# Splitting the source values of a new layer on VectorE instead of GpSimd, in a nine-layer graph attention network

## The edit

The five small instructions of `split_sources` are issued by DVE rather than by POOL, with the same operands and the same chain of semaphores. In the encoder they stand behind all maxima of the chunk in question; in the slots they stand behind the mask and the maxima of slot 59, 76, 92, 111 (chunks 0 to 3 of the next layer) and 11 (chunk 4 of the present one).

```diff
@@ block.gpsimd @@
-                def split_sources(k, c):
-
-                    f = chunk_number(k, c)
-                    al_s = al[:, k % 2, tile_range(c), 0]
-                    cols = lambda n: src_cols[:, :, PIECES + n]
-                    pool.wait_ge(al_ready, f + 1)
-                    if f:
-
-                        pool.wait_ge(src_turned, f)
-                    nc.gpsimd.tensor_tensor(cols(0), al_s, nothing[:, :], ALU.add).then_inc(src_step, 1)
...
-                for c in range(CHUNKS):
-                    split_sources(0, c)
                 for l in range(LAYERS):
                     last_layer = l == LAYERS - 1
                     if l:
                         divide(l - 1, CHUNKS - 1)
-                        split_sources(l, CHUNKS - 1)
...
-                    for c in range(PARTED):
-                        if not last_layer:
-                            split_sources(l + 1, c)
                     for c in range(PARTED, CHUNKS - 1):
                         divide(l, c)
-                        if not last_layer:
-                            split_sources(l + 1, c)
@@ block.vector @@
+                def split_sources(k, c):
+
+                    f = chunk_number(k, c)
+                    al_s = al[:, k % 2, tile_range(c), 0]
+                    cols = lambda n: src_cols[:, :, PIECES + n]
+                    dve.wait_ge(al_ready, f + 1)
+                    if f:
+
+                        dve.wait_ge(src_turned, f)
+                    nc.vector.tensor_tensor(cols(0), al_s, nothing[:, :], ALU.add).then_inc(src_step, 1)
+                    dve.wait_ge(src_step, 4 * f + 1)
+                    nc.vector.tensor_tensor(src_rest[:, :], al_s, cols(0), ALU.subtract).then_inc(src_step, 1)
+                    dve.wait_ge(src_step, 4 * f + 2)
+                    nc.vector.tensor_tensor(cols(1), src_rest[:, :], nothing[:, :], ALU.add).then_inc(src_step, 1)
+                    dve.wait_ge(src_step, 4 * f + 3)
+                    nc.vector.tensor_tensor(src_rest[:, :], src_rest[:, :], cols(1), ALU.subtract).then_inc(src_step, 1)
+                    dve.wait_ge(src_step, 4 * f + 4)
+                    nc.vector.tensor_tensor(cols(2), src_rest[:, :], nothing[:, :], ALU.add).then_inc(src_cols_ready, 1)
+
...
                         if slot < 0 and t // PER == c:
                             take_max(0, m)
+                    split_sources(0, c)
...
+                    for c in range(CHUNKS):
+                        k = l + 1 if c < CHUNKS - 1 else l
+                        if slot == SPLITS[c] and 0 < k < LAYERS:
+                            split_sources(k, c)
...
+SPLITS = (59, 76, 92, 111, 11)
```

## What the kernel has to compute

```python
def _gat_conv(x, src, dst, W, a_src, a_dst, b, n):
    h = x @ W
    al_s = h @ a_src
    al_d = h @ a_dst
    e = jax.nn.leaky_relu(al_s[src] + al_d[dst], NEG_SLOPE)
    m = jax.ops.segment_max(e, dst, num_segments=n)
    ex = jnp.exp(e - m[dst])
    denom = jax.ops.segment_sum(ex, dst, num_segments=n)
    alpha = ex / (denom[dst] + EPS)
    out = jax.ops.segment_sum(alpha[:, None] * h[src], dst, num_segments=n)
    return out + b

# in the network, with h = relu(layernorm(x)):
h = jax.nn.relu(h @ enc_W[0] + enc_b[0])
h = jax.nn.relu(h @ enc_W[1] + enc_b[1])
h = h @ enc_W[2] + enc_b[2]
for i in range(9):
    h = jax.nn.relu(_gat_conv(h, src, dst, conv_W[i], conv_att_src[i], conv_att_dst[i], conv_b[i], n))
# three decoder layers and a sigmoid follow; the result is added to x
```

## The kernel as it stood

| what | value |
|---|---|
| time, median of 3 runs | 2717.54 us (2714.88 to 2719.81) |
| the profiled execution, its own time | 2716.48 us |
| the profiled execution, its span | 2714.7 us |
| PE busy | 2185.3 us (80%) |
| DVE busy | 2135.0 us (79%), 3659 instructions |
| ACT busy | 2003.7 us (74%) |
| POOL busy | 248.0 us (9%), 334 instructions |
| chain that ended last, by engine | PE 35%; DVE 27%; issue 12%; ACT 10%; POOL 2% |
| PE waiting at L1784 for L1543 of POOL, whole span | 32.7 us in 17 waits, longest 7.2 us |
| the split of one chunk on POOL | 5 instructions of 125x5 elements, 45 splits in all |

### Its profile

The page is one execution under the profiler, slowest core; times in us unless marked ns, Lnnn a source line. Parts: engine busy times, 40 slices in busy tenths (PEclk is TensorE's granted clock), DMA queues, the critical chain, the costliest instruction groups (busy, mean ns, idle before and its releaser), DMA issues.

```text
span 2714.7 us, 44620 instructions
## 1 busy us (share of the span) xinstructions
PE 2185.3 (80%) x16033; PEld 1899.2 (70%) x16033; DVE 2135.0 (79%) x3659; ACT 2003.7 (74%) x2777; POOL 248.0 (9%) x334
## 2 busy tenths in 40 slices
PE   0677745888888888888898888888888888888997
PEld 0444423778877777778787778777777787777885
DVE  3999944898788778888887888888788888878642
ACT  0799923767878777787787778778778778777884
POOL 0000012011001001000110011010001101000100
PEclk9999966989999999999999999999999999999997
DMA  3000010000000000000000000000000000000000
GB/s 112 0 0 0 0 28 2 1 1 1 2 1 1 1 2 1 1 1 2 1 1 2 1 1 1 2 1 1 2 1 1 1 2 1 1 1 8 11 20 16
DMA packets 19304, 15.98 MB, mean 6 GB/s; under 512 B 3763, under 2 KB 18712, under 8 KB 19032
## 3 DMA queue, kind: packets, MB, share of 16 engines
q1 hardware_dynamic: 19016, 13.08, 1.7%
q0 software_dynamic: 96, 0.32, 0.0%
HBM read 11.56 MB, written 6.00 MB: 6 GB/s over the span
## 4 chain that ended last, share of the span: by engine, by line
PE 35%; DVE 27%; issue 12%; ACT 10%; POOL 2%; DMA 0%; SPq 0%; DVEq 0%; POOLq 0%; ACTq 0%
PE psum L1878 22%; DVE ring L1697 11%; DVE largest L1649 11%; PE psum L1859 6%; ACT ring L2062 3%; ACT psum L2055 3%; PE psum L1769 2%; DVE peak L1658 2%; PE psum L1760 1%; PE psum L1829 1%; PE psum L1754 1%; ACT held_sums L2079 1%; ACT dst_rows L2031 1%; POOL src_rest L1541 0%; ACT drop_row L2036 0%
## 5 line engine op out<-in xcount | busy, mean ns | idle before, releaser
L1878 PE MATMUL psum<-hidden,ring 125*125 125x129 f32 x11250 | 1526.4, 283 | 51.4 <-ACT held_sums L2079 47.2
L1878 PEld LDWEIGHTS psum<-hidden,ring 125*125 125x125 f32 x11250 | 1371.2, 193 | 128.9 <-issue 65.3
L1697 DVE SCALAR_TENSOR_TENSOR ring<-psum,counts 125x625 f32<-125x625 f32 x1125 | 896.1, 804 | 403.5 <-PE psum L1859 397.8
L2055 ACT ACTIVATE psum<-drop_row,al_drop 125x625 f32<-125x625 f32 x1125 | 869.9, 784 | 453.6 <-DVE ring L1697 451.2
L1649 DVE SCALAR_TENSOR_TENSOR largest<-counts,al_tiny,largest 125x625 f32<-125x625 int8 (+1 forms) x738 | 875.2, 1186 | 31.7 <-ACT al_tiny L1992 30.2
L2062 ACT ACTIVATE ring<-ring 125x1250 f32<-125x1250 f32 x563 | 693.4, 1232 | 0.9 <-DVE ring L1697 0.8
L1859 PE MATMUL psum<-dst_rows,src_rows 125*125 125x512 bf16 x2250 | 506.1, 307 | 156.7 <-ACT psum L2055 153.6
L1859 PEld LDWEIGHTS psum<-dst_rows,src_rows 125*125 125x125 bf16 x2250 | 265.7, 138 | 203.0 <-ACT psum L2055 161.0
L393 PE MATMUL psum<-code_hot,lane_hot 128*125 128x500 bf16 x628 | 199.1, 441 | 67.3 <-DVE code_hot L339 67.3
L393 PEld LDWEIGHTS psum<-code_hot,lane_hot 128*125 128x125 bf16 x628 | 120.7, 192 | 145.4 <-DVE code_hot L339 112.8
L429 ACT ACTIVATE counts<-sums 125x500 int16 (+2 forms) x157 | 169.7, 1081 | 17.6
(11 more groups left out here) (151 smaller groups left out, 1030.6 us busy)
## 6 DMA issues: line engine op xcount, KB each, us to landing
windows_d<-packed_d SPq DMA_DIRECT2D x1, 4084.0 KB
hidden<-in_x SPq DMA_DIRECT2D x10, 312.5 KB
out<-hidden SPq DMA_DIRECT2D x5, 312.5 KB
all_firsts<-firsts_d SPq DMA_DIRECT2D x1, 664.1 KB
weights<-in_L_gnn_conv_W SPq DMA_DIRECT2D x1, 576.0 KB, 6.8
att<-in_L_gnn_conv_att_src SPq DMA_DIRECT2D x1, 576.0 KB, 7.8
att<-in_L_gnn_conv_att_dst SPq DMA_DIRECT2D x1, 576.0 KB, 8.3
layer_weights<-in_L_gnn_conv_W SPq DMA_DIRECT2D x9, 64.0 KB, 1.9
```

What stands on the lines that cost most here:

```text
L1697: nc.vector.scalar_tensor_tensor(out=ring[0:LANES, n % RING, :], in0=bent(n), scalar=0.0, in1=counts[:, t, chunk_columns(c)], op0=ALU.min, ...
L1878: last = nc.tensor.matmul(sums(i), ring[0:LANES, n % RING, LANES * i:LANES * (i + 1)], hidden[0:LANES, l % 2, t, :], start=first and i % 3 ...
L2055: nc.scalar.activation(bent(n), drop_row[:, G % ROWS_KEPT, :], ACT.Relu, bias=al_drop[:, l % 2, t, 0:1]).then_inc(bent_ready, 1)
```

## Forecast, written ahead of the run

No engine alone was taken to bound the slots: DVE, ACT and PE hand each slot round. Terms 18 - 6 + 8.5 gave +20 us on 2717.5 us, thus 2738 us, with a range from 2720 to 2757 us.

## Measured

The kernel now needs 1.4% more time.

The changed kernel took 2758.89 us (median of 4 runs, 2749.01 to 2762.69) beside 2718.68 us for the kernel before: a ratio of 1.014, 95% interval 1.0107 to 1.0173, or about 38 us (29 to 47) slower. Timed again later beside 9 runs of before, it took 2755.73 us against 2721.75 us, ratio 1.0131 (1.0106 to 1.0156); those two medians are 34 us apart.

The account below looks back on a forecast made before the run.

Parts of the forecast that it names:

- +18 us of VectorE work in the slots: Slots: 40 splits of about 1.1 us add 44 us on DVE, of which 40% arrives at the end.
- -6 us of TensorE waits saved there: Slots: PE's 7.8 us of waits for the split should vanish, most of it on the path.
- +8.5 us in the encoder: Encoder: splits behind the maxima end 1 us later for chunks 0 to 2, 5.5 us for chunk 3; chunk 4 unchanged.
- 40% of VectorE's added time: Slots: share of DVE's added 44 us taken to arrive at the end, somewhat over DVE's share of the chain.
- 27% share of the chain of waits: Slots: part of the span for which the chain that ended last goes through DVE; PE has 35%, POOL 2%.
- 313 us of waits for TensorE: Slots: DVE's idle time waiting for PE, into which part of the added 44 us was to fall.
- the 7.8 us that the forecast went by: PE's waits for the split, which the forecast placed in the slots and expected to vanish.
- The forecast's strongest way to the other side: DVE's idle time absorbs nearly all 44 us, PE's waits go, masks and maxima gain: some 2709 us; faster by over 0.2%: 0.10.
- 1 us for each of chunks 0 to 2: Encoder: behind the maxima on DVE, each of these chunks' splits would end 1 us later than on POOL.
- 5.5 us for chunk 3: Encoder: maxima end at 449.08 us, so the split ends near 450.2 us, 5.5 us later, with PE's next matmuls behind it.

## Review

### Why the prediction was right in its direction and short by half

The forecast was slower by 20 us, from +18 us of VectorE work in the slots, -6 us of TensorE waits saved there, and +8.5 us in the encoder. The measured loss is 38 us (29 to 47), and 34 us between the medians of a second timing.

**The main cause: VectorE's instructions ahead of masks that ACT and TensorE already await.** With all splits left on GpSimd and the same five small instructions run by VectorE on scratch tiles in the same slots, the kernel took 2749.19 us, 27.5 us over before: some three quarters of the whole loss, with nothing changed but VectorE's time. With only the forty real splits of the slots moved it was 31 us. And with the split of chunk 3 three slots later, where VectorE waits for TensorE anyway, the changed kernel took 2746.83 us, a ratio to before of 1.0088 and not 1.014 (1.0131 in the second timing), some 12 to 14 us less with the same amount of VectorE work. Some 7 us of that are the eight delays of 0.9 us; the rest came back in the few slots behind them and is not explained by VectorE's time alone. So what counts is what stands behind the work, not how much idle time the engine has in all.

**The step that failed: that 40% of VectorE's added time would arrive.** It was taken from VectorE's 27% share of the chain of waits, raised somewhat because the splits stand beside maxima, and from its 313 us of waits for TensorE. Neither says where in a layer the time lies. The splits stand at five fixed slots, and at 33 of the forty places VectorE had no idle time to give: it waited 0.17 us at the most for TensorE ahead of the next mask. Each split holds VectorE for 0.91 us (1.1 us was forecast), some 37 us for forty, and those 33 show up as steps in the starts of the exponentials, mostly 0.7 to 0.9 us, 29.6 us in all: about 80% of the added time and not 40%. At the seven other places (slot 11 or 59 of even layers) VectorE had waited 0.65 to 0.72 us for TensorE, and only 0.1 us is left. Behind slot 111 of layer 5 ACT already waited 1.49 us for the mask before the change, afterwards 2.42 us. The idle time lay elsewhere: 2.5 us of it in one piece behind slot 114 of that layer. All this could be read from the kernel before, since a timeline of each of the five places shows whether VectorE waits before the next mask.

**The gain of 6 us that did not come.** TensorE's waits for the pieces did vanish among the slots, as forecast (5.7 us; the 7.8 us that the forecast went by hold one wait of 2.1 us of the encoder's last chunk), but they vanish as well when GpSimd goes on making the pieces and VectorE only does spare work: at slot 92 of layer 2 TensorE's 0.50 us for the pieces went, and its wait for the mask just ahead grew by 0.90 us. Cost and gain fell on one place, where the larger counts. They were summed as if they were separate. With only the slots' splits moved, the kernel was 31 us slower (25 to 38) and not the 22 us that a gain of that kind would have left of the 27.5 us; since the 27.5 us have an interval of their own (22 to 33), it is the trace that carries this.

The forecast's strongest way to the other side also had the masks and maxima gain from an idle GpSimd. They did not: five wide maxima of the encoder take 7.75 us with GpSimd at work beside them and 7.75 us without.

**The encoder: nearly right as a stage, too much for the whole.** Forecast were 1 us for each of chunks 0 to 2 and 5.5 us for chunk 3. The stage became 6.0 us longer. Chunk 3's part came as forecast, since its split has to wait for 8.9 us of maxima; the small delays of chunks 0 to 2 did not add up (the first maxima of chunks 0 and 3 were 0.8 and 1.3 us later than before, 0.5 us in all). At the end it is worth less: with the encoder's splits alone moved the kernel took 2722.02 us, not slower than before (ratio 0.9982 to 1.0004), and put back on GpSimd they left the changed kernel 2.7 us faster (2753.02 us against 2755.73 us), a difference that five runs of each do not tell from nothing or from 6 us. Layer 0 takes back a part: 2.7 us less with the changed kernel's encoder than with GpSimd's, 3.7 us less than before where the encoder's splits alone were moved. By what, is not shown.

**What stays open.** Steps of 29.6 us and some 0 to 3 us of the encoder leave 1 to 8 us of the measured 34 to 38. TensorE's clock is the candidate: in the slots, slow rows of the summing matmuls ran 52 to 55 us above their time at full clock in the four traces with forty splits, or spare ones, at the change's slots, and 37 to 48 us in the four others, before and the split of chunk 3 at slot 114 among them. The lowest of these, 37 us, belongs to the kernel with only chunk 3's split moved, though it has such a stretch at slot 111 in all nine layers, so no single place can be charged for it; its own loss was 6 us (2.5 to 9.5), no more than its eight steps of 0.9 us. No run set the clock apart from the waits that go with it.

The Trainium skill, "Perfetto Trace Analysis", section "Optimizing Scalar/DVE Operations", says that where VectorE is saturated, moving work off it, even to GpSimd, may make sense, and warns that the two share a port, so that this might not help. The runs bear out the first half, though VectorE was busy for only 79% on average: with the small work on GpSimd, busy for 9%, the kernel is 34 to 38 us faster. The second half shows on GpSimd's side only, as told below.

### What to carry to other kernels

Price work that moves to another engine by its place: see, at each place, who waits for the next instruction behind it, and how long the engine itself waits before that instruction. A wait of 0.7 us took up all but 0.1 us of a split of 0.91 us; where there was none, the split arrived nearly whole. A saved wait and a new delay in front of the same instruction are not summed; the larger one counts. If the work has to be there, put it where the engine itself waits: the same five instructions cost 0.9 us at slot 111 and next to nothing at slot 114, three slots later.

### What the runs showed of the hardware

GpSimd's small instructions stretch to the length of VectorE's beside them. Timeline of the kernel before, chunk 0 of the encoder, and then slot 111 of layer 5:

```profile
389.86 6.19 DVE L1649 SCALAR_TENSOR_TENSOR largest<-counts,al_tiny,largest 125x1250 f32<-125x1250 int8 x4
389.97 1.47 POOL L1537 TENSOR_TENSOR src_rest<-al,src_cols 125x5 f32<-125x5 f32 x1
391.51 1.49 POOL L1539 TENSOR_TENSOR src_cols<-src_rest,nothing 125x5 bf16<-125x5 f32 x1
...
1917.84 0.20 POOL L1541 TENSOR_TENSOR src_rest<-src_rest,src_cols 125x5 f32<-125x5 f32 x1
```

Beside maxima of about 1.5 us each an instruction of five elements per partition takes 1.47 to 1.49 us, beside maxima of half the width 0.82 to 0.84 us, beside a mask 0.20 us. VectorE does not pay for it: with GpSimd idle in the encoder the maxima take a median of 1520 ns, with it 1521 ns, and five wide ones 7.75 us in a row either way. The maxima read both operands from SBUF, the mask one of its two from PSUM. The Trainium skill, "SBUF — State Buffer", section "SBUF: two separate sides", has a rule for this: a VectorE instruction with two SBUF inputs and a GpSimd instruction that reads SBUF take a shared port in turn, each for its whole length. The trace agrees on GpSimd's side in both cases; that VectorE waits in its turn, no row here shows. So the split of chunk 1 on GpSimd took 7.5 us (406.06 to 413.56 us), one instruction to each maximum. Behind the maxima VectorE does it in 0.91 us, but has to finish all five of them first, and the split ended 0.9 us later, counted from the chunk's first maximum.
